# Second mode mix: line modes by 64x64 matmul tiles, gate parts formed in the first mix, other order of memset and line loads

## What was changed

The line modes of the second mix come out of 128 matmuls (64x64 weights, 128 columns): per group of four channels and image two banks are filled, rows of modes on the partitions that `lines.V` wants, and each bank is copied whole, 128x512, ScalarE for the first image and VectorE for the second, 16 copies in all. The gates' load, sigmoid, split and stores go from the second mix to the first, with the pieces of the split put between the bank copies of VectorE, and tiles of their own in SBUF; the loads back stay in the second mix, ahead of the lines. GpSimd's memset of `XBD` goes ahead of the wait for `alpha` and the product made of it. The groups 5 and 7 of the lines no longer wait for the gates' stores. A square root of one element is put behind the second bank copy of ScalarE in the first mix.

```diff
@@ -611,7 +611,7 @@
 
 
 def phase_mix(pg, name, X, tot, coefs, projT, spectra, stats, st, low, S=None, lines=None, cross=None, D=None, before=None,
-              corners_stored=None, gate_parts=None, mixers=None):
+              corners_stored=None, gates=None, mixers=None):
 
 
 
@@ -685,13 +685,11 @@
 
         ACT_MOVES = Q if lines else Q // 2
         TB = 3
-        VB = 4
+        VB, VC = 4, 4
         whole = 2
         moved = Q + (whole * B if lines else 0)
         if lines:
-            v_done = pg.sem(name + "_v_done")
-            v_out = [pg.sem(f"{name}_v_out{i}") for i in range(2)]
-            gates = Gates(pg, lines, gate_parts)
+            v_done, v_out = ([pg.sem(f"{name}_{n}{b}") for b in range(B)] for n in ("v_done", "v_out"))
         turns = [(b, 1) for b in range(B)] + [(b, 0) for b in range(B)]
 
         def diagonal(q, i4, b):
@@ -717,13 +715,14 @@
             src = pg.ps[:, 4 + r].rearrange("p (i b q j) -> p b j q i", i=Q, b=B, q=MQ)
             return to[:, b, :, r, :].rearrange("p j (q i) -> p j q i", i=Q), src[:, b]
 
-        def v_copy(k):
-
-            for e in range(2):
-                src = pg.ps[e * 2 * M:(e + 1) * 2 * M, k % VB].rearrange("p (b h n r) -> p b h n r", b=B, h=2, r=RF)
-                for r in range(RF):
-                    yield (lines.V[r * 2 * M:(r + 1) * 2 * M, :, :, 2 * k + e::C].rearrange("p n h b -> p b h n"),
-                           src[:, :, :, :, r])
+        def v_bank(g, b):
+
+            return pg.ps[:, 2 * ((g + 1) % VB) + b]
+
+        def v_copy(g, b):
+
+            return (lines.V[:, :, :, b * C + g * VC:b * C + (g + 1) * VC].rearrange("p n h c -> p c h n"),
+                    v_bank(g, b).rearrange("p (c h n) -> p c h n", c=VC, h=2))
 
         def result(b):
             return S[:, b, :, 0:2, :].rearrange("p q r m -> p q (r m)")
@@ -738,22 +737,22 @@
                             for b in range(B):
                                 r0 = (half * B + b) * C
                                 sp.dma_start(pg.alpha[r0:r0 + C, :], before[:, b, 2:3]).then_inc(pg.alpha_in, 16)
-                    gates.load(sp)
                     sp.dma_start(pg.conv_w[:, 0:4, :], mixers[0]).then_inc(pg.conv_in, 16)
                     sp.dma_start(pg.conv_b[:, :], mixers[1]).then_inc(pg.conv_in, 16)
+                else:
+                    gates.load(sp)
                 sp.wait_ge(pj_cleared, 1)
                 for i4 in range(Q):
                     r0 = i4 * C
                     sp.dma_start(pj[r0:r0 + C, r0:r0 + C], projT).then_inc(pj_in, 16)
+                if not lines:
+                    gates.store(sp)
                 if lines:
                     for stored in corners_stored:
                         sp.wait_ge(stored, NU // len(corners_stored) * 16)
-
-                    for g in (0, 1, 3):
-                        lines.load(sp, g)
-                    gates.store(sp)
                     gates.fetch(sp)
-                    for g in (5, 7):
+
+                    for g in (0, 1, 3, 5, 7):
                         lines.load(sp, g)
                     sp.wait_ge(mix_done, MQ)
                     for g in (2, 4, 6):
@@ -763,6 +762,9 @@
                     sp.dma_start(stats, st[0:C]).then_inc(st_out, 16)
                 if lines:
                     sp.wait_ge(st_out, 16)
+                else:
+                    for dumped in gates.dumped:
+                        sp.wait_ge(dumped, 16)
 
             @block.tensor
             def _(pe):
@@ -867,19 +869,26 @@
                 if lines:
 
                     pe.wait_ge(tr_out, 2 * len(turns))
-                    both = flat_bd[:, 0:per].rearrange("p (c m) -> p c m", c=C)
-                    for k in range(C // 2):
-                        pg.wait(pe, v_out[k % 2], 2 * RF * ((k - VB) // 2 + 1))
-                        nc.tensor.matmul(pg.ps[:, k % VB], both[:, 2 * k:2 * k + 2].rearrange("p c m -> p (c m)"),
-                                         pg.t("EH"), start=True, stop=True).then_inc(v_done, 1)
+                    eh = pg.t("EH").rearrange("p (b l r) -> p b r l", b=B, r=RF)
+                    for g in range(C // VC):
+                        for b in range(B):
+                            pg.wait(pe, v_out[b], g - VB + 1)
+                        for j in range(VC):
+                            for r in range(RF):
+                                for b in range(B):
+                                    mm = nc.tensor.matmul(v_bank(g, b)[r * 2 * M:(r + 1) * 2 * M, j * HALF * 2 // RF:(j + 1) * HALF * 2 // RF],
+                                                          SX[b][:, g * VC + j].rearrange("p r m -> p (r m)"),
+                                                          eh[b * 2 * M:(b + 1) * 2 * M, b, r], start=True, stop=True)
+                                    if (j, r) == (VC - 1, RF - 1):
+                                        mm.then_inc(v_done[b], 1)
 
             @block.gpsimd
             def _(pool):
+                nc.gpsimd.memset(XBD[:, 0:CUT].rearrange("p q j r e i b -> p (q j r e i b)"), 0.0).then_inc(cleared, 1)
                 if lines:
                     pool.wait_ge(pg.alpha_in, 2 * B * 16)
                     nc.gpsimd.tensor_scalar(pg.minus[:, :], ident, pg.alpha[:, :], -1.0, ALU.mult, ALU.mult
                                             ).then_inc(pg.minus_done, 1)
-                nc.gpsimd.memset(XBD[:, 0:CUT].rearrange("p q j r e i b -> p (q j r e i b)"), 0.0).then_inc(cleared, 1)
                 pool.wait_ge(dc_real, 1)
                 pool.wait_ge(s_out, moved)
                 flat = result_t[:].rearrange("p b q r m -> p (b q) r m")
@@ -901,10 +910,13 @@
                             op = nc.scalar.activation(dst, src, ACT.Identity, scale=rs[i4 * C:(i4 + 1) * C, b:b + 1])
                         op.then_inc(diag_done[n], 1)
                 for n in range(MQ // 2):
-                    if lines and n == 0:
-                        gates.act_sigmoid(act)
                     act.wait_ge(mix_done, 2 * n + 2)
                     nc.scalar.copy(T[:, n, :], pg.ps[:, n]).then_inc(t_out, 1)
+                    if not lines and n == 0:
+                        gates.act_sigmoid(act)
+                    if not lines and n == 1:
+
+                        nc.scalar.activation(pg.root[:, :], pg.ones[:, :], ACT.Sqrt)
                 for a in range(ACT_MOVES):
                     act.wait_ge(proj_done, whole + a + 1)
                     nc.scalar.copy(*moved_to_s(a)).then_inc(s_out, 1)
@@ -936,10 +948,10 @@
                         for b in range(B):
                             nc.scalar.activation(*unmoved(low, r, b), ACT.Identity, scale=st[:, b, 2:3]).then_inc(low_out, 1)
                 if lines:
-                    for k in range(0, C // 2, 2):
-                        act.wait_ge(v_done, k + 1)
-                        for dst, src in v_copy(k):
-                            nc.scalar.mul(dst, src, -1.0).then_inc(v_out[0], 1)
+                    for g in range(C // VC):
+                        act.wait_ge(v_done[0], g + 1)
+                        dst, src = v_copy(g, 0)
+                        nc.scalar.mul(dst, src, -1.0).then_inc(v_out[0], 1)
 
             @block.vector
             def _(dve):
@@ -1007,8 +1019,6 @@
                     xb = X[:, b].rearrange("p q r m -> p (q r m)")
                     op = nc.vector.tensor_scalar(xb, xb, rs[:, b:b + 1], None, ALU.mult)
                 link(nc.vector.tensor_tensor(gain, var, rs, ALU.mult))
-                if lines:
-                    gates.dve_split(dve)
                 for n in range(MQ // 2):
                     dve.wait_ge(ranks_done, n + 1)
                     src = pg.ps[:, 4 + n % 2].rearrange("p (q e g r f m) -> p e f q g r m", q=2, e=2, g=Q, r=2, f=2)
@@ -1016,6 +1026,13 @@
                     for e, q in itertools.product(range(2), range(2)):
                         op = nc.vector.tensor_copy(dst[:, e, q], src[:, e, e, q])
                     op.then_inc(ranks_out, 1)
+                    if not lines and n == 0:
+                        gates.dve_part(dve, 0)
+                        gates.dve_rest(dve, 0)
+                    if not lines and n == 1:
+                        gates.dve_part(dve, 1)
+                if not lines:
+                    gates.dve_rest(dve, 1)
                 if lines:
                     for r in range(2):
                         dve.wait_ge(proj_done, r + 1)
@@ -1061,6 +1078,7 @@
                         S[:, :, :, 0:2, 0].rearrange("p b q r -> p (b q) r"), -0.5,
                         X[:, :, :, 1:3, 0].rearrange("p b q r -> p (b q) r"), ALU.mult, ALU.add))
                     link(nc.vector.scalar_tensor_tensor(x00, s00, 0.5, x00, ALU.mult, ALU.add))
+                    gates.dve_part(dve, 2)
                 dve.wait_ge(sums_done, 1)
 
 
@@ -1089,10 +1107,10 @@
                     link(nc.vector.tensor_tensor(st[:, :, 5], st[:, :, 1], cc, ALU.mult))
```

(66 more changed lines are left out.)

## What the kernel has to compute

```python
def _L2_conv_ref(x, coeff_real, coeff_imag, proj):        # _L0_conv_ref is the same
    x_ft = jnp.fft.rfftn(x, axes=(-2, -1))
    coeff = (coeff_real + 1j * coeff_imag).astype(jnp.complex64)
    Wt = jnp.einsum('or,rabi->oabi', proj.astype(jnp.complex64), coeff)
    sub = jnp.einsum('bcij,ocij->boij', x_ft[..., :m1, :m2], Wt[:, :, :m1, :m2])     # m1 = m2 = 32
    out_ft = jnp.zeros((x.shape[0], OUT_CH, Hf, Wf), jnp.complex64)
    out_ft = out_ft.at[..., :m1, :m2].set(sub.astype(jnp.complex64))
    return jnp.fft.irfftn(out_ft, s=(x.shape[-2], x.shape[-1]), axes=(-2, -1))

def _L3_conv_ref(inp, weights, conv_w, conv_b):
    w_up, w_down, w_left, w_right = jax.nn.sigmoid(weights)      # weights: 4 x 256 x 256
    ...            # four scans: out[i] = relu(w[i-1] * out[i-1] + x[i])
    ctx = jnp.concatenate([lc, rc, uc, dc], axis=1)
    out = jnp.einsum('bkhw,ck->bchw', ctx, conv_w) + conv_b[None, :, None, None]
    return jnp.maximum(out, 0.0)

x = x + _L0_conv_ref(_gn(x), L0_conv_coeff_real, L0_conv_coeff_imag, L0_conv_proj)
x = x + _L1_conv_ref(_gn(x))
x = x + _L2_conv_ref(_gn(x), L2_conv_coeff_real, L2_conv_coeff_imag, L2_conv_proj)
x = x + _L3_conv_ref(_gn(x), L3_conv_weights, L3_conv_conv_w, L3_conv_conv_b)
```

## Baseline

| | |
|---|---|
| time before, median of 3 runs | 691.45 us (689.76 to 691.75) |
| the profiled execution: its time | 692.4 us |
| the profiled execution: span of the slowest core (core 4) | 690.5 us |
| spans of the cores | 678.8 to 690.5 us |
| PE / DVE / ACT / POOL busy | 578.5 / 569.8 / 429.4 / 286.6 us |

### One profiled run, no edit

How to read it: one execution, slowest core, us unless ns; L and a number is a source line. 1 busy time by engine, 2 the same in 40 slices (tenths; PEclk the granted TensorE clock), 3 DMA queues, 4 the chain that set the end, 5 groups by cost and what they waited for, 6 DMA issues and landing times.

```text
span 690.5 us, 18274 instructions; the slowest of 8 cores (678.8 to 690.5 us)
## 1 busy us (share of the span) xinstructions
PE 578.5 (84%) x7170; PEld 291.1 (42%) x7170; DVE 569.8 (83%) x1105; ACT 429.4 (62%) x818; POOL 286.6 (42%) x409
## 2 busy tenths in 40 slices
PE   2799986779873658689999999999699899999995
PEld 0244553564431534345444454555243333333332
DVE  2699975447793836699999899999899999999993
ACT  1665744235662628755555455555389899989997
POOL 0000001000002000034554444454399999999997
PEclk9999996969985769999999999999799999999999
DMA  8999930029633979223377676643345555565553
GB/s 260 278 286 305 295 122 2 4 83 338 202 92 105 212 203 202 44 56 93 93 168 179 168 181 154 166 130 94 84 142 182 179 177 181 184 181 175 182 184 124
DMA packets 97558, 112.06 MB, mean 162 GB/s; under 512 B 8896, under 2 KB 76352, under 8 KB 97344
## 3 DMA queue, kind: packets, MB, share of 16 engines
q1 hardware_dynamic: 97280, 110.89, 57.6%
q10 hardware_dynamic: 192, 0.00, 0.0%
HBM read 71.40 MB, written 38.54 MB: 159 GB/s over the span
## 4 chain that ended last, share of the span: by engine, by line
PE 21%; ACT 12%; DVE 8%; SPq 7%; issue 6%; DMA 2%; POOL 1%; ACTq 0%; POOLq 0%; DVEq 0%
PE ps L1723 13%; ACT modes L1786 7%; ACT s_cu L1772 5%; DVE s_ncx L1611 4%; SPq L1535 3%; PE ps L1709 3%; SPq L200 3%; PE ps L1715 2%; DVE s_dx L1621 2%; DVE low L1599 2%; PE ps L1689 2%; SPq L1533 1%; PE ps L1697 1%; DMA s_part<-modes 1%; POOL modes L1663 1%
## 5 line engine op out<-in xcount | busy, mean ns | idle before, releaser
L1657 POOL TENSOR_TENSOR s_u<-low,images 128x256 f32<-128x256 f32 x224 | 163.2, 729 | 99.3 <-DVE low L1599 92.9
L1611 DVE TENSOR_TENSOR_SCAN s_ncx<-ps,images 128x512 f32<-128x512 f32 x112 | 135.8, 1212 | 0.0
L1621 DVE TENSOR_TENSOR_SCAN s_dx<-ps,s_ncx 128x255 f32<-128x255 f32 x192 | 120.6, 668 | 0.1
L1599 DVE SCALAR_TENSOR_TENSOR low<-s_u,ps 128x256 f32<-128x256 f32 x253 | 99.5, 393 | 9.9 <-PE ps L1689 5.3
L1723 PE MATMUL ps<-s_cu,conv_w 64*64 64x256 f32 x1024 | 83.6, 397 | 19.4 <-ACT s_cu L1772 19.4
L1772 ACT ACTIVATE s_cu<-s_u 128x512 f32<-128x512 f32 x127 | 80.1, 631 | 24.3 <-POOL s_u L1657 22.4
L1723 PE MATMUL ps<-s_ncx,conv_w 64*64 64x256 f32 x1024 | 80.9, 387 | 4.7 <-ACT modes L1782 4.7
L1663 POOL TENSOR_TENSOR modes<-modes,images 128x256 f32<-128x256 f32 x112 | 81.7, 730 | 5.5 <-ACT modes L1798 2.0
L1782 ACT COPY modes<-ps 128x512 f32<-128x512 f32 x64 | 37.5, 586 | 55.3 <-PE ps L1723 41.4
L1786 ACT ACTIVATE modes<-ps,conv_b 64x256 f32<-64x256 f32 x128 | 60.0, 469 | 1.6
L1723 PE MATMUL ps<-s_dx,conv_w 64*64 64x256 f32 x768 | 59.3, 379 | 0.0
(11 more groups left out here) (238 smaller groups left out, 1034.6 us busy)
## 6 DMA issues: line engine op xcount, KB each, us to landing
images<-in_x SPq DMA_DIRECT2D x16, 1024.0 KB, 14.0
out<-modes SPq DMA_DIRECT2D x64, 256.0 KB, 2.3
images<-s_part SPq DMA_DIRECT2D x61, 256.0 KB, 3.4
images<-in_L_real SPq DMA_DIRECT2D x16, 512.0 KB, 11.3
images<-in_L_imag SPq DMA_DIRECT2D x16, 512.0 KB, 15.6
s_part<-modes SPq DMA_DIRECT2D x61, 128.0 KB, 2.0
s_part<-modes SPq DMA_DIRECT2D x122, 64.0 KB, 2.1
images<-in_x SPq DMA_DIRECT2D x28, 256.0 KB, 5.0
```

Source lines behind the costliest of these rows:

```text
L1599: op = nc.vector.scalar_tensor_tensor(carry[at % 2][:, :], prev, 0.0, g, ALU.max, ALU.mult)
L1611: nc.vector.tensor_tensor_scan(line(m, ncx[i][:].rearrange("p r w -> p (r w)")), line(m, pg.ps[:, H_GATES[m % 2]]), line(m, xs[tile_of(m)] ...
L1621: op = nc.vector.tensor_tensor_scan(line(m, dx[i][:, r, 1:W]), line(m, pg.ps[:, H_GATES[m % 2], r * W:(r + 1) * W][:, body]), line(m, ncx[ ...
L1657: op = nc.gpsimd.tensor_tensor(u[i][:, r, :], carry[at % 2][:, :], x, ALU.subtract)
```

## Expected

The second mix was taken as a chain of waiting stages, its last bound by evictions, the scans untouched. Terms -12.5 - 1.8 - 3 + 0.7 = -16.6 us gave 675 us, range 667 to 682.

## Measured

Run time went down by 1.6%.

The changed kernel takes 681.49 us (median of 4 runs, 677.87 to 681.81) against 691.49 us (689.76 to 691.75) for the kernel before in the same measurement: ratio of the runs 0.9844, 95% interval 0.9817 to 0.9870. The medians differ by 10.0 us, 1.4%, and the ratio says 1.6%: it is faster, by less than the 16.6 us that had been forecast.

A forecast was written before the change was run, and what follows sets the result against it.

The forecast's parts named there:

- line modes: Second mix, last stage: bound by evictions at 22 us; whole-bank copies and 128 smaller matmuls make it 9 to 10, 12.5 less.
- memset: Second mix, ahead of alpha: placing GpSimd's memset earlier removes a wait of 1.8 us.
- first mix: First mix: VectorE's 7.1 us idle before its bank copies hides most of the split; third store may hold block's end: +0.7 us.
- the split: Second mix: VectorE's 8.3 us leave it, but TensorE also stood 7.5 us in "issue"; 3 us gained, between 0 and 8.
- late instructions: Second mix, line-mode stage: with fill and some late TensorE instructions, matmuls of about 6.9 us become a stage of 9 to 10.
- Line loads beside the mix delay TensorE's instructions: Second mix matmuls: line loads held responsible for TensorE's 7.5 us in "issue", 4.0 at once; they now run throughout.

## Looking back

### Why the prediction was right on the direction and too high on the gain

The main cause of the gain: the last stage of the second mix, from its first line-mode matmul to the first matmul of the scans, fell from 22.2 to 12.1 us on the median core, and the median span fell by 10.1 us (684.8 to 674.7); the time went from 691.49 to 681.49 us. It took two parts of the change together. With the new stage but the gates still made in the second mix this stretch took 18.9 us; with the gates moved but the old stage, 22.2; with both, 12.1. Against the kernel before, the mean span of the same four cores (0, 1, 6 and 7) fell by 3.0 us with the one (gates in the second mix), by 2.5 with the other (old stage), and by 10.5 with both; each of these kernels also has the early memset. The range, 667 to 682 us, held the time only just, and in part by luck: the 3 us counted for a shorter mix can't be found there, while the same move of the gates shortened the end of the block by a path that was not in the sum. Three steps were wrong in size (line modes, memset, first mix), one in its reason (the split), and one cost was left out (the end of the block).

- **The line-mode stage would fall from 22 to 9 to 10 us.** It fell to 12.1 us. The matmuls were sized well (6.9 us forecast; 32 records took 0.91 us once nothing else held them, 7.3 us in all), and so were the copies (0.6 to 1.05 us allowed; 1.07 and 1.13 us measured on the slowest core, but following each other every 0.93 us). With copies of 0.6 and 0.7 us, written to plain runs of memory, the stage stayed at 12.8. The "late instructions" were allowed for within the 9 to 10 us; they cost a stop of TensorE of 0.5 to 2.8 us after 218 of the 256 records. Left out were the clock, which was at half for a part of the stage on three of eight cores and then gave a pair of banks every 1.6 to 1.7 us, and the end of the block.
- **The end of the block was not looked at.** This cost was at nothing in the sum, without a reason. The SyncE queue issues 48 line transfers and only then the store of the statistics, and the block ends when that has landed, 5 to 6 us later. In the kernel before, on core 0, it was issued at

```profile
275.86 0.60 SPq L763 DMA_DIRECT2D s_stats<-m_st  x1
```

  and waited for (waits of the SyncE queue)

```profile
SPq L732 <- DMA s_stats<-m_st: 5.5, 1, 5.5
```

  so it landed at 282.0 us, 2.4 us ahead of the end of the last copy, VectorE's, at 284.35. Over the eight cores it was 1.1 to 6.5 us ahead. No row showed a wait for it on TensorE, since the copies were later. Twelve microseconds taken from the copies alone would have met this wait at once, and did: 18.9 us with the gates left where they were. In the changed kernel it still ended the block on three of the eight cores. With the gates left there and that one store issued from ScalarE's queue instead, the stage took 13.5 us, with the scans 0.3 to 0.5 us behind the last copy on every core.
- **The split leaving the second mix would give 3 us there.** In the mix itself it gave little that is clear of the differences between cores: 24.7 us with the gates gone, 25.0 with them back, and 1.5 us in the mean of three kernels each, whose cores lie between 19.4 and 28.6 us. TensorE stands for 5 to 7 us in these matmuls either way, and VectorE's 8.3 us of split mostly fit beside that. With the line loads moved behind the mix the stops fell to 2.2 us and the stage to 17.9, and there the gates cost 3.7 us. What the move did give is at the end of the block: without the wait for the gates' three stores the queue of line loads runs dry earlier, its last issue (the store of the statistics) coming 2.0 to 7.5 us after the stage's start and no longer 11.7 to 15.7. With the gates moved the new stage took 12.1 us and no longer 18.9; 5.4 of these 6.8 us are the store, as they also go when it alone is taken out of the queue. The prediction had a gain from the move, and the wrong reason for it.
- **The memset ahead of alpha removes 1.8 us.** It removed 0.8 us on the median core (9.2 to 8.4 us from the block's start to the first mix matmul). The full 1.6 to 1.8 us were gained on three cores, among them the slowest, from which the 1.8 us had been read; on the other five it was 0.4 to 0.9.
- **The first mix would lose 0.7 us.** It lost nothing: 36.9 before, 36.4 after. The three parts of the split ran in VectorE's idle time, which shrank from 7.1 to 2.1 us, and the third store landed 0.4 us or more before the last work of the block ended.
- **Line loads beside the mix delay TensorE's instructions.** Both parts are shown. The stops grow with the loads, 6.4 us with and 2.2 us without. And they end with the fetch of instructions: in the mix they come 128 matmul records apart, or twice that, where no semaphore is waited for; with as many weight loads 128 records are 256 instructions; and, in the traces of all eight kernels, each of the 192 stops over 0.5 us ends 1.2 to 1.8 us after a packet of 16 KB from the DMA queue of instructions has landed. The packet itself takes 1.20 us in the median with the loads moved behind the mix and 1.35 in the changed kernel, so what the loads add comes mostly before it starts; how stays open. The Trainium skill, "Runtime: NRT & Kernel Launch", Instruction fetch mechanics, says that an engine's instructions are refilled in blocks of 256 by a DMA queue of its own; the distance between the stops and the queue in this trace agree. Its remark that the cost is mostly hidden does not hold here: 6.4 us of stops beside the line loads, and 2.2 us with none beside the mix.

So the sum failed less in its rows than in its bounds: each saving was taken from one wait, and the next wait in line, a store of a few hundred bytes at the end of a full queue, was not on the list.

### What to carry to other kernels

Before a stage is shortened by more than a few microseconds, list everything that the end of its block waits for and by how much each is early; here a tiny store behind 8 MB of loads was 1.1 to 6.5 us early, and 12 us were to be cut. A small store that others wait for belongs in another engine's queue, which took 5.4 us off here, or ahead of the bulk transfers, which no run tried. And a cost that hides behind a stop is worth little until the stop goes: the same split cost 0.3 to 1.5 us beside the line loads and 3.7 without them.

### What the runs showed of the hardware

A copy of a 128x512 bank into SBUF took 0.60 us on ScalarE and 0.69 us on VectorE with a plain target, and 1.13 and 1.07 us (means of the slowest core) where, by the kernel's access pattern, each element went 512 bytes from the last. The Trainium skill, "Vector Engine (DVE) Microarchitecture Reference", Measured stream behaviour on trn2, gives 1.71 against 1.05 ns per column for a two-input XOR whose target hops 4 KiB at every element, a ratio of 1.6; the two copies of VectorE differ by 1.5 here. The scattered copies' durations overlap: on ScalarE they are 1.1 us long in the profile and start every 0.93 us.

A store of 0.8 KB issued from SyncE's queue behind line loads at 200 GB/s took 4.4 to 7.2 us to land after its issue. A stop of TensorE in a run of matmuls that waits for nothing ended 1.2 to 1.8 us after a 16 KB packet of the "instruction" queue had landed, in all 192 stops of over 0.5 us. And 32 matmul records of 64x64 by 128 columns took 0.91 us at a granted clock of 1.00 and 1.71 us at 0.50.
